# A graph network on one core: edge tiles that are fetched by rows, one of every turn, two turns' indices read at once

## The diff under test

The last tile of every turn but a phase's first and last goes by rows. A pair is now turns 2i+1 and 2i+2, with 13 pairs in a phase in place of 14; the first and the last turn stand outside the loop and gather all their tiles. For each partition one read brings the indices of the pair's two turns into two registers, without the check of their bounds, and two row DMAs follow. SyncE keeps 64 of the partitions, spread over seven slots of eight in place of six, and ScalarE 64. The rows are counted in 16 semaphores of 8 partitions each in place of 8 of 16. VectorE waits for both tiles of a pair at the first of them.

```diff
-PAIRS = TURNS // 2
-FETCH_SEMS = 8
-PER_SEM = P // FETCH_SEMS
-SP_ROWS = [11, 11, 11, 11, 11, 9, 0, 0]
+
+PAIRS = TURNS // 2 - 1
+PER_SEM = 8
+SP_ROWS = [10, 9, 9, 9, 9, 9, 9, 0]
+ACT_FROM = sum(SP_ROWS)
...
-        fetched = sb("fetched", [P, PAIRS * F])
+        fetched = sb("fetched", [P, 2 * PAIRS * F])
...
-        def fetch_row(eng, k, i, p):
+        idx_by_turn = src_idx_pad.rearrange("p (g u) -> p g u", u=S * U)
+
+        def fetch_rows(eng, kind, k, i, p):
             if p % PER_SEM == 0:
 
-                eng.wait_ge(fetch_in[p // PER_SEM], (i + PAIRS * k) * (16 * PER_SEM) + 16)
-            column = (i * (2 * S) + (2 * S - 1)) * U + (U - 1)
-            row = eng.value_load(src_idx_pad[p:p + 1, bass.ds(column, 1)], min_val=0, max_val=NPAD - 1)
-            eng.dma_start(fetched[p:p + 1, bass.ds(i * F, F)], table[bass.ds(row, 1), :]).then_inc(fetch_in[p // PER_SEM], 16)
+                eng.wait_ge(fetch_in[p // PER_SEM], (i + PAIRS * k) * (32 * PER_SEM) + 16)
+            _, lines = nc.values_load_multi_w_load_instructions(
+                idx_by_turn[p:p + 1, bass.ds(i * 2 + 1, 2), S * U - 1], engines=[kind], min_val=0, max_val=NPAD - 1,
+                skip_runtime_bounds_check_because="a node's row of the table: a remainder times J plus a quotient below J")
+            for turn, line in enumerate(lines):
+                eng.dma_start(fetched[p:p + 1, bass.ds((i * 2 + turn) * F, F)],
+                              table[bass.ds(line, 1), :]).then_inc(fetch_in[p // PER_SEM], 16)
...
-                with sp.Fori(0, G // each) as i:
+
+                def store_slots(i, fetching):
                     for q in range(each):
                         n = i * each + q
                         s = q % S
-                        for p in range(sum(SP_ROWS[:q]), sum(SP_ROWS[:q + 1])):
-                            fetch_row(sp, k, i, p)
+                        if fetching:
+                            for p in range(sum(SP_ROWS[:q]), sum(SP_ROWS[:q + 1])):
+                                fetch_rows(sp, mybir.EngineType.SP, k, i, p)
                         sp.wait_ge(summed, n + (G * k + S + 1))
                         sp.dma_start(partial_v[:, bass.ds(n * (U * F), U * F)], rows[:, s]).then_inc(stored[s], 16)
...
+                with sp.Fori(0, PAIRS) as i:
+                    store_slots(i, True)
+                store_slots(PAIRS, False)
...
-                        for u in range(U - 1 if q == 2 * S - 1 else U):
+                        for u in range(U - 1 if by_row and s == S - 1 else U):
...
+                gather_turn(TURNS * k, False)
+                with pool.Fori(0, PAIRS) as i:
+                    gather_turn(i * 2 + (TURNS * k + 1), True)
+                    gather_turn(i * 2 + (TURNS * k + 2), True)
+                gather_turn(TURNS * k + TURNS - 1, False)
...
                 with act.Fori(0, PAIRS) as i:
-                    for p in range(P // 2, P):
-                        fetch_row(act, k, i, p)
+                    for p in range(ACT_FROM, P):
+                        fetch_rows(act, mybir.EngineType.Activation, k, i, p)
...
                                 if by_row:
-                                    for part in range(FETCH_SEMS):
-                                        v.wait_ge(fetch_in[part], (i + PAIRS * k) * (16 * PER_SEM) + (16 * PER_SEM + 16))
+                                    if not second:
+                                        for part in fetch_in:
+                                            v.wait_ge(part, (i + PAIRS * k) * (32 * PER_SEM) + (32 * PER_SEM + 16))
...
+                add_turn(0)
+                with v.Fori(0, PAIRS) as i:
+                    step.enter(i, 2 * S * (U + 1 + weighted * len(PARTS)))
+                    add_turn(i * 2 + 1, i, 0)
+                    add_turn(i * 2 + 2, i, 1)
                     step.leave(PAIRS)
+                add_turn(TURNS - 1, None, 1)
```

More of the change, by code:

```diff
@@ L56 @@
 assert U % 2 == 0
-assert sum(PARTS) == U and PARTS[-1] == 1 and TURNS % 2 == 0 and sum(SP_ROWS) == P // 2 and len(SP_ROWS) == 2 * S
+assert sum(PARTS) == U and PARTS[-1] == 1 and TURNS % 2 == 0 and ACT_FROM % PER_SEM == 0 and len(SP_ROWS) == 2 * S
 assert BN_PARTS * BN_LEN == N and BN_LEN <= 512
@@ L250, in gnn_program @@
         rows_in = [[sem("rows_in%d_%d" % (s, q)) for q in range(len(PARTS))] for s in range(S)]
-        fetch_in = [sem("fetch_in%d" % q) for q in range(FETCH_SEMS)]
+        fetch_in = [sem("fetch_in%d" % q) for q in range(P // PER_SEM)]
         summed = sem("summed")
@@ L483, in gather_edges, with gather_turn @@
                 pool.wait_ge(table_out, 16 * NC * (k + 1))
[L484 to L487, removed]
+                def gather_turn(turn, by_row):
+                    for s in range(S):
+                        n = turn * S + s
                         pool.wait_ge(idx_ready, n + 1)
@@ L854, in _, with fetch_edges @@
             nc.scalar.activation(dinv[:], small[:, 0], ACT.Sqrt).then_inc(root_in, 1)
-            def fetch_rows(k):
+            def fetch_edges(k):
                 act.wait_ge(table_out, 16 * NC * (k + 1))
@@ L981, in _ @@
             for k in range(PHASES):
-                fetch_rows(k)
+                fetch_edges(k)
                 take_carries(k)
@@ L1203, in add_runs, with add_turn @@
                 settle()
[L1204 to L1209, removed]
+                def add_turn(at, i=None, second=0):
+                    turn = at + TURNS * k
+                    for s in range(S):
+                        here = at * S + s
+                        n = turn * S + s
                         if k == 0:
@@ L1214, in add_runs @@
                             q = PART_OF[u]
+                            by_row = i is not None and s == S - 1 and q == len(PARTS) - 1
                             if u == 0 or PART_OF[u - 1] != q:
                                 n_in = PARTS[q]
-                                by_row = slot == 2 * S - 1 and q == len(PARTS) - 1
                                 if by_row:
-                                    for part in range(FETCH_SEMS):
-                                        v.wait_ge(fetch_in[part], (i + PAIRS * k) * (16 * PER_SEM) + (16 * PER_SEM + 16))
+                                    if not second:
+                                        for part in fetch_in:
+                                            v.wait_ge(part, (i + PAIRS * k) * (32 * PER_SEM) + (32 * PER_SEM + 16))
                                 elif s == S - 1 and q == len(PARTS) - 1:
-                                    v.wait_ge(rows_in[s][q], (i + PAIRS * k) * 16 + 16)
+                                    v.wait_ge(rows_in[s][q], 32 * k + 16 + 16 * second)
                                 else:
@@ L1226, in add_runs @@
                                 if weighted:
-                                    fresh = fetched[:, bass.ds(i * F, F)] if by_row else rows[:, s, u * F:(u + n_in) * F]
+                                    fresh = fetched[:, bass.ds((i * 2 + second) * F, F)] if by_row else rows[:, s, u * F:(u + n_in) * F]
                                     fresh = fresh.rearrange("p (u f) -> p u f", f=F)
@@ L1233, in add_runs @@
                             v.sem_inc(v_go, 1)
-                            taken = fetched[:, bass.ds(i * F, F)] if by_row else rows[:, s, u * F:(u + 1) * F]
+                            taken = fetched[:, bass.ds((i * 2 + second) * F, F)] if by_row else rows[:, s, u * F:(u + 1) * F]
                             step.up(nc.vector.scalar_tensor_tensor(
@@ L1238, in add_runs @@
                             if k == 0:
-                                pair, at = slice(u // 2, u // 2 + 1), bass.ds(n * U + u // 2 * 2, 2)
+                                pair, tiles = slice(u // 2, u // 2 + 1), bass.ds(n * U + u // 2 * 2, 2)
                                 if u % 2 == 0:
-                                    hot(hot_lo[:, s % 2, pair], src_lo, at, P)
+                                    hot(hot_lo[:, s % 2, pair], src_lo, tiles, P)
                                 else:
-                                    ins = hot(hot_hi[:, s % 2, pair], src_hi, at, J)
+                                    ins = hot(hot_hi[:, s % 2, pair], src_hi, tiles, J)
                                     if u == U - 1:
@@ L1248, in add_runs @@
                         v.sem_inc(summed, 1)
-                        ahead = bass.ds((i * (2 * S) + (slot + S)) * U, U)
+                        ahead = bass.ds((here + S) * U, U)
                         nc.vector.tensor_copy(idx[:, s], src_idx_pad[:, ahead]).then_inc(idx_ready, 1)
                         step.up(nc.vector.tensor_copy(mask_g[:, s], mask_pad[:, ahead]))
+                add_turn(0)
[3 more added lines that the diff above has]
+                    add_turn(i * 2 + 2, i, 1)
                     step.leave(PAIRS)
+                add_turn(TURNS - 1, None, 1)
                 settle()
```

## What the kernel has to compute

```python
msg = x[src] * edge_atten                # GIN rounds; other rounds without or with another weight
agg = jax.ops.segment_sum(msg, dst, num_segments=n)
h = agg + x
h = h @ W1[i] + b1[i]
...
x = jax.nn.relu(h @ W2[i] + b2[i])
```

## Where the time went without the edit

| what | value |
|---|---|
| time, median of 3 runs | 24767.94 us (24767.11 to 24814.05) |
| profiled execution: its own time, its span | 24767.49 us, 24765.7 us |
| GpSimd busy | 18354.3 us, 74% of the span |
| VectorE busy | 9028.1 us, 36% |
| TensorE busy, ScalarE busy | 2036.7 us (8%), 930.0 us (4%) |
| DMA, mean over the span | 69 GB/s |
| chain that ended last: GpSimd, "issue" | 28%, 10% |

### Profiler output for the unedited kernel

One profiled execution on the slowest core, in us unless ns is written; L12 is line 12 of the kernel. 1 busy time (PEld: TensorE's weight loads), 2 busy tenths in 40 slices (PEclk: granted clock), 3 DMA queues, 4 the chain that ended last, 5 costly groups with the idle time before them and its releaser, 6 DMA issues. The chain is left out here.

```text
span 24765.7 us, 263225 instructions
## 1 busy us (share of the span) xinstructions
PE 2036.7 (8%) x9830; PEld 1631.0 (7%) x9830; DVE 9028.1 (36%) x32533; ACT 930.0 (4%) x1380; POOL 18354.3 (74%) x18217
## 2 busy tenths in 40 slices
PE   2002000000100021111111200100010010001001
PEld 2001000000100021111111200000010010001001
DVE  5333222222222356666666422222233323332333
ACT  0000000000000011111111000000000000000000
POOL 4777777777777778888888677777767767776775
PEclk9999999999999975555555555555555555555555
DMA  1222332232222245555555322222222212222221
GB/s 50 54 53 54 80 81 80 72 81 79 65 68 68 57 111 102 104 103 104 104 102 104 103 54 54 52 53 54 53 49 54 54 46 54 55 53 46 54 53 43
DMA packets 1641037, 1709.89 MB, mean 69 GB/s; under 512 B 902329, under 2 KB 1121347, under 8 KB 1638736
## 3 DMA queue, kind: packets, MB, share of 16 engines
q0 software_dynamic: 759488, 706.62, 17.7%
q1 hardware_dynamic: 621376, 983.21, 11.3%
q10 hardware_dynamic: 258048, 2.58, 0.5%
HBM read 842.35 MB, written 850.64 MB: 68 GB/s over the span
## 5 line engine op out<-in xcount | busy, mean ns | idle before, releaser
L493 POOL DMA_INDIRECT rows<-table,idx x13986 | 13243.9, 947 | 4842.9 <-issue 4595.8
L1235 DVE SCALAR_TENSOR_TENSOR rows<-rows,mask_g 128x64 f32<-128x64 f32 x13986 | 4007.3, 287 | 9066.8 <-DMA rows<-table,idx 7470.8
L548 POOL DMA_INDIRECT by_src<-big,add_idx x1568 | 2511.7, 1602 | 493.8 <-issue 439.6
L528 POOL DMA_INDIRECT rows<-table_s,idx x1568 | 1509.1, 962 | 478.5 <-issue 455.1
L1230 DVE TENSOR_TENSOR rows<-rows,edge_w 128x448 f32<-128x448 f32 (+3 forms) x1302 | 517.7, 398 | 3063.9 <-DMA rows<-table,idx 3041.4
L691 PE MATMUL ps_last<-rows,chain 128*128 128x64 f32 x18 | 6.2, 446 | 15811.5 <-DVEq L1248 15811.5
L517 POOL DMA_INDIRECT agg<-partial,nidx x882 | 864.1, 980 | 289.8 <-issue 248.7
L804 PE MATMUL ps_main<-big,own 128*128 128x128 f32 x3136 | 725.6, 425 | 4249.5 <-ACT big L951 4249.5
L691 PEld LDWEIGHTS ps_last<-rows,chain 128*128 128x128 f32 x18 | 4.6, 314 | 15813.0 <-DVEq L1248 15813.0
L804 PEld LDWEIGHTS ps_main<-big,own 128*128 128x128 f32 x3136 | 677.9, 328 | 4297.2 <-issue 4297.2
L865 ACT COPY carry_rows<-ps_last 128x64 f32<-128x64 f32 x9 | 1.9, 212 | 17801.5 <-PE ps_last L691 17801.5
(11 more groups left out here) (189 smaller groups left out, 4659.4 us busy)
## 6 DMA issues: line engine op xcount, KB each, us to landing
partial<-rows SPq DMA_DIRECT2D x1008, 448.0 KB
rows<-table,idx POOLq DMA_INDIRECT x13986
fetched<-table SPq DMA_DIRECT2D x8064, 0.2 KB
fetched<-table ACTq DMA_DIRECT2D x8064, 0.2 KB
fill_t<-zeros SPq DMA_DIRECT2D x224, 448.0 KB
big<-sorted_src_row SPq DMA_DIRECT2D x196, 512.0 KB
big<-fill_t SPq DMA_DIRECT2D x196, 512.0 KB
partial<-own SPq DMA_DIRECT2D x196, 512.0 KB, 2.8
```

What stands on the lines that cost most here:

```text
L493: pool.indirect_dma_start(out=rows[:, s, u * F:(u + 1) * F], out_offset=None, in_=table, in_offset=bass.IndirectOffsetOnAxis(ap=idx[:, s, ...
L528: pool.indirect_dma_start(out=rows_s[:, h, u * H:(u + 1) * H], out_offset=None, in_=table_s, in_offset=bass.IndirectOffsetOnAxis(ap=idx1[: ...
L548: pool.indirect_dma_start(out=by_src[u % K1], out_offset=bass.IndirectOffsetOnAxis(ap=add_idx[:, h, u:u + 1], axis=0), in_=merged[:, h, u ...
L1235: step.up(nc.vector.scalar_tensor_tensor(rows[:, s, u * F:(u + 1) * F], before, mask_g[:, s, u:u + 1], taken, ALU.mult, ALU.add))
```

## A guess before measuring

GpSimd's gathers were taken as the limit: 108 fewer at 1.293 us save 139.7 us, less perhaps a few microseconds for longer code and tight slots, with SyncE narrowly keeping up. Forecast 24,640 us, range 24,600 to 24,780.

## On the chip

Slower: a run takes 4.6% more time than it did.

The changed kernel takes 25919.6 us (25914.91 to 25921.79), the kernel before 24767.95 us: a ratio of 1.0462, 95% interval 1.0449 to 1.0476. It is slower by some 1,152 us.

A forecast was written before the change was run, and what follows sets the result against it.

The forecast's parts named there:

- a gather left out is worth its period while GpSimd is the limit: GpSimd's gather loops: 12 fewer gathers in each of 9 phases, 108 at 1.293 us each, save 139.7 us.
- a second row needs another DMA issue and its address, but no second read: Row fetches on SyncE and ScalarE: the second row adds 0.560 us issue and 0.069 us address on ScalarE, no read.
- The forecast 137: SyncE's queue: about 108 us occupied per pair plus 29 us more makes 137, narrowly keeping up with GpSimd's 142.
- dropping the bounds check saves one register operation and the assertion: Index reads of the row fetchers: one of two FUSED_REGOPS (0.121 us) and the SEQ_ASSERT (0.026 us) fall away.
- the rest of SyncE's work could be read from the last phases: SyncE's queue: idle 448.5 of 1800 us, so occupied about 108 of a pair's 143.5 us, stores included.
- the four buffers give some 45 us of slack: Gather buffers, if SyncE falls behind: some 45 us of slack per phase reduces the loss over 13 pairs.
- ScalarE needs 125 us a pair: ScalarE's row fetches: 1.96 us for two rows, 125 us a pair, against GpSimd's 142 us.
- The way to the other side: Two-value read costs a second TENSOR_LOAD (0.276 us) or the check stays: SyncE's pair 155 us, total near 25,700 us.
- Slower: Whole kernel: the outcome that the change makes it slower, chance 0.18, against faster 0.72 and within 0.2% 0.1.

## Afterwards

### Why the prediction was wrong

The main cause of the loss: reading two values into registers takes 1.8 times as long as reading one (487 against 276 ns on SyncE), and with 64 such reads SyncE takes 149 us for a pair of turns (a mean of 149.0 in phase 0, 158.9 in phase 1, where it also stores zeros), whose 110 gathers GpSimd could do in 138. With one value read in place of two, and both DMAs of a partition kept (both then fetch the same row), the kernel took 24646.4 us in place of 25919.6.

- **That a gather left out is worth its period while GpSimd is the limit** held, but the period was taken too long. The sum was 108 x 1.293 = 139.7 us, and the 1.293 spread all idle time before gathers over them, also that outside the loops (one wait alone was 270.2 us). Within a loop of the kernel before, 222 gathers took 278 us, 1.25 us each, which makes 135 us of 108; with the reads made cheap the kernel gained 126 us (24646.4 against 24772.2 us on the same chip). For the same reason GpSimd's pair after the change was put at 142 us, where it takes 138.1 (mean of 11 pairs in phase 0, with one value read).
- **That "a second row needs another DMA issue and its address, but no second read"** is the step that failed: it put the second value at nothing. There is one instruction, but it went from 276 to 487 ns on SyncE. For each of SyncE's 64 partitions the sum added a DMA issue and its address and took off the bounds check, 0.537 + 0.069 - 0.147 = 0.459 us, 29 us on a pair; with 0.211 for the second value it is 0.67 us, 43 us on a pair. SyncE's work in a pair before was put at 108 us, out of a pair of 143.5 us; in the last phase the trace shows pairs of 139 us, some 35 of them idle, so about 104 us. 104 + 43 and the 2.4 us that SyncE still waits in a pair make 149.4; the trace shows 149.2 in that phase. The forecast 137 stood so near the 138 of GpSimd that 13.5 us decided the sign. The Trainium skill, page "Runtime: NRT & Kernel Launch", section "Instruction fetch mechanics", states about 200 ns per register for a TENSOR_LOAD, even in bulk; that page is on the runtime's loads, from HBM. Here, in a kernel's loads from SBUF, the second register adds 211 ns, which agrees in size.
- **That dropping the bounds check saves one register operation and the assertion** held: the trace shows one FUSED_REGOPS a read in place of two, and no SEQ_ASSERT.
- **That the rest of SyncE's work could be read from the last phases** missed the stores of zeros that SyncE also issues in phases 1 to 3. They cost nothing visible while SyncE idled; once it was full, its pair took 158.9 us in phase 1. Those two phases lost 218 and 219 us and phase 3 165 us, where the six others lost 86 to 101.
- **That the four buffers give some 45 us of slack** was a little high; no run measured the slack by itself, but the phases agree on a value. In phase 0 the mean pair of SyncE is 149.0 us, so 13 x (149.0 - 138.1) = 142 us, less 15 of saved gathers, would be lost without slack; 88 were lost, which leaves 39. In phase 1, with zeros, 13 x (158.9 - 138.1) = 270, less 15, against a loss of 218, leaves 37.
- **That ScalarE needs 125 us a pair** failed for the same reason: it took 141.6 us (13 pairs in 1840.8 us), and 125.2 with one value read. By the trace it is the second limit: with half of SyncE's rows left out, and ScalarE's kept at 140.5 us a pair, the kernel took 24787.4 us, no better than before.
- **The way to the other side** that the prediction named, a dearer read that lets SyncE fall behind, is what happened. It had 155 us for SyncE's pair and 25,700 us in all; SyncE lay 11 us a pair over GpSimd and not 13 in the phases without zeros, and the zeros made up for more than that. "Slower" had a chance of 0.18, though no read of two values stood in the trace before and nothing there spoke for the price of one.

That SyncE and not ScalarE carried the loss is shown by the two halves: half of SyncE's rows left out took 24787.4 us, half of ScalarE's 25905.2. That late stores suffice, with hardly any wait of VectorE for late rows (10.7 us in the last phase in place of 428.4), is shown by letting VectorE take the rows of the pair before: 25750.6 us. Why the profile's chain of waits put 29% of the changed kernel on ScalarE's queue and 3% on SyncE's stays open; later rows raise the same semaphores that VectorE waits for, which may mislead it, but that was not tried.

### What to carry to other kernels

Count an instruction that reads several values into registers by the value, not by the instruction, when it stands on an engine whose time is nearly full. Before work is moved onto an idle-looking queue, add up that queue's period in every phase and compare it with the period of the engine that sets the pace: an engine a few per cent over its share loses the excess in every round: here 11 us a pair, where the pair gains about one gather of 1.25 us. If the chain names an engine, halve that engine's work and see.

### What the runs showed of the hardware

A TENSOR_LOAD of two neighbouring turns' indices from SBUF took 487 ns on SyncE and 497 on ScalarE, of one 275 and 276, with the rest of the loop as it was. An issue of a row DMA cost SyncE 538 ns and ScalarE 552 also when two followed each other directly. With 26 tiles a phase fetched by rows in place of 14, a gather's instruction took 949 ns, 947 before.
